# A graph network on one core: the comparison results of the row look-up stored interleaved

**Profile.** The page is one execution under the profiler, slowest core; times in us unless marked ns, Lnnn a source line. Parts: engine busy times, 40 slices in busy tenths (PEclk is TensorE's granted clock), DMA queues, the critical chain, the costliest instruction groups (busy, mean ns, idle before and its releaser), DMA issues.

```text
span 1336.1 us, 27336 instructions
## 1 busy us (share of the span) xinstructions
PE 1281.9 (96%) x9168; PEld 1069.7 (80%) x9168; DVE 1073.8 (80%) x2105; ACT 946.9 (71%) x1913; POOL 955.2 (71%) x992
## 2 busy tenths in 40 slices
PE   7899999999999989799999999999999999999994
PEld 5678877887777767599999888888888888888883
DVE  5777777777877667678888777899999998888885
ACT  2466666666666656477777677788878888888884
POOL 6777777777777772576666771777777777777777
PEclk9899999999999999899999999999999999999998
DMA  5344444444544442467777775776666643333331
GB/s 159 91 97 112 109 117 117 115 97 97 126 98 115 111 101 63 119 165 188 196 190 192 196 194 150 175 189 181 174 180 184 184 119 96 100 102 102 103 97 63
DMA packets 298677, 179.17 MB, mean 134 GB/s; under 512 B 233393, under 2 KB 237819, under 8 KB 298517
## 3 DMA queue, kind: packets, MB, share of 16 engines
q1 hardware_dynamic: 265717, 144.78, 40.4%
q0 software_dynamic: 31424, 30.95, 10.3%
q10 hardware_dynamic: 1396, 1.68, 0.4%
HBM read 120.32 MB, written 60.01 MB: 135 GB/s over the span
## 4 chain that ended last, share of the span: by engine, by line
PE 85%; POOL 6%; issue 3%; DVE 2%; DMA 2%; ACT 1%; SPq 1%; POOLq 0%; DVEq 0%; ACTq 0%
PE psF L861 15%; PE psE L861 10%; PE psM L861 10%; PE psM L854 6%; POOL er L724 5%; PE psF L854 5%; PE psF L875 5%; PE psG L861 4%; PE psG L909 4%; PE psM L934 3%; PE psM L945 3%; PE psE L965 3%; PE psM L936 3%; PE psM L946 3%; PE psG L854 2%
## 5 line engine op out<-in xcount | busy, mean ns | idle before, releaser
L724 POOL DMA_INDIRECT er<-in_x,edges x376 | 369.2, 982 | 114.6 <-issue 113.1
L724 POOL DMA_INDIRECT er<-x_rows,rows x196 | 184.9, 943 | 109.3 <-issue 53.3
L724 POOL DMA_INDIRECT er<-h_rows,rows x196 | 189.9, 969 | 86.3 <-issue 59.4
L808 POOL DMA_INDIRECT out_rows<-held,edges x196 | 193.1, 985 | 59.7 <-issue 59.7
L1832 DVE TENSOR_TENSOR_SCAN psM<-same,psM 64x512 f32<-64x512 f32 x98 | 125.2, 1277 | 10.9 <-DMA inv<-inv_line 4.2
L1771 DVE TENSOR_REDUCE n_var<-held 128x8 f32<-128x512 f32 x98 | 67.0, 684 | 78.9 <-ACT held L1263 75.5
L861 PE MATMUL psM<-bd_c,held 128*128 128x128 f32 x784 | 125.0, 275 | 0.0
L861 PE MATMUL psF<-bd_u,f_U 128*128 128x128 f32 x632 | 122.4, 275 | 0.9 <-issue 0.8
L861 PE MATMUL psF<-bd_c,f_xT 128*128 128x128 f32 x632 | 122.2, 275 | 0.0
L861 PEld LDWEIGHTS psM<-bd_c,held 128*128 128x128 f32 x784 | 108.2, 192 | 9.7 <-DVE held L1783 5.4
L861 PEld LDWEIGHTS psF<-bd_u,f_U 128*128 128x128 f32 x632 | 97.5, 192 | 12.4 <-ACT f_U L1259 7.3
(11 more groups left out here) (238 smaller groups left out, 3642.7 us busy)
## 6 DMA issues: line engine op xcount, KB each, us to landing
xd<-in_x SPq DMA_DIRECT2D x98, 256.0 KB
out_rows<-g_out SPq DMA_DIRECT2D x98, 256.0 KB
held<-src_line SPq DMA_DIRECT2D x49, 256.0 KB, 4.4
x_rows<-held SPq DMA_DIRECT2D x98, 128.0 KB
same<-same_line SPq DMA_DIRECT2D x98, 128.0 KB
inv<-inv_line SPq DMA_DIRECT2D x98, 128.0 KB
h_rows<-late SPq DMA_DIRECT2D x98, 128.0 KB, 2.3
same<-same_line SPq DMA_DIRECT2D x49, 130.0 KB
```

What stands on the lines that cost most here:

```text
L724: pool.indirect_dma_start(into, None, table, bass.IndirectOffsetOnAxis(index, 0)).then_inc(s, 16)
L808: pool.indirect_dma_start(out, bass.IndirectOffsetOnAxis(edges[:, SIDX, t:t + 1], 0), held[:, t * H:(t + 1) * H], None, bounds_check=bound ...
```

**Starting point.**

| | before |
|---|---|
| time, median of 3 runs | 1337.92 us (1336.21 to 1341.29) |
| the profiled execution's own time | 1337.75 us |
| its span in the profile | 1336.1 us |
| TensorE (PE) busy | 1281.9 us, 96% |
| VectorE (DVE) busy | 1073.8 us, 80% |
| ScalarE (ACT) busy | 946.9 us, 71% |
| GpSimd (POOL) busy | 955.2 us, 71% |
| share of TensorE in the chain that ended last | 85% |

**Reference program.**

```python
# x (100000, 64), edges (25000) sorted by dst, fp32
# layer 0
messages = relu(concat([x[dst], x[src], edge_attr]) @ W_m1 + b_m1) @ W_m2 + b_m2
aggregated = segment_sum(messages, dst, N)
updated = relu(concat([x, aggregated]) @ W_u1 + b_u1) @ W_u2 + b_u2
x1 = layernorm(x + layernorm(x + updated) * gamma + beta)
# layer 1, twice: h @ W_s + (segment_sum(h[src], dst, N) * inv_deg) @ W_n + b
out = layernorm(x1 + sage_conv(relu(sage_conv(x1, ...)), ...))
```

**Patch.** The tile `l_step` holds, for each of two buffers `b`, the results of the comparisons `a` = 0 and 1 of `n` = 512 sources. Before, the 512 results of one `a` lie side by side. After, the two results of one source lie side by side, so each comparison writes every second bf16 element, and each matmul of `look1` reads every second one. Sizes, instructions and their order are the same.

```diff
-        l_step = part(2 * EC).bitcast(BF16).rearrange("p (b a n) -> p b a n", b=2, a=2)
+        l_step = part(2 * EC).bitcast(BF16).rearrange("p (b n a) -> p b a n", b=2, a=2)
```

**Estimate beforehand.** The prediction took TensorE to bound the first edge stage. With comparisons kept at 480 ns and matmuls at the same pace, its terms summed to 0, leaving 1338 us, range 1332 to 1350.

**After the run.** The kernel now needs 0.61% more time.

The kernel takes 1346.64 us in the median of 4 runs (1343.43 to 1349.70), against 1337.07 us before (4 runs, 1335.29 to 1341.29): a ratio of 1.0061, 95% interval 1.0038 to 1.0084. The change costs 0.6%, about 9.6 us.

A forecast was written before the change was run, and what follows sets the result against it.

The forecast's parts named there:

- likeliest case: Whole kernel: time within 0.5% of before, staying at 1338 us; chance 0.75.
- TensorE bounds the stage: First edge stage, ending at about 540 us: TensorE busy 100.00 of 100 us between 160 and 360 us, so it bounds.
- A comparison that lost its faster mode could only free GpSimd: First edge stage: losing the comparison's faster mode could only free GpSimd, which was said not to bound this stage.
- The comparison stays at 480 ns: VectorE's 98 look-up comparisons: 480 ns median expected to stay, since no skill condition on the faster mode names the step.
- TensorE reads a 4-byte step at the same pace: Look-up matmuls on TensorE: 0.215 us each for 512 bf16 columns, expected unchanged at a 4-byte step, adding nothing.
- The feared doubling to 1380 us: Look-up matmuls: each of 196 grows by 0.215 us, all 42 us reach the end, 1380 us; chance about one in eight.
- Nothing is added, so 1338 us: Whole kernel: nothing added or taken out, no instruction's duration changed, sum 0, time stays at 1338 us.
- Slower by over 0.5%: Whole kernel: the outcome slower by over 0.5%, given a chance of 0.20.
- 0 to 8 us for a comparison that lost its faster mode: VectorE, first edge stage: a lost mode adds 98 x 0.2 = 20 us of work, mostly hidden; 0 to 8 us at the end.

**Why the prediction held in its range and missed in its likeliest case.**

**The main cause.** The change makes the kernel 0.6% slower (1337.07 to 1346.64 us) because a comparison that writes every second bf16 element keeps GpSimd's gathers of edge rows from finishing while comparisons run back to back on VectorE, and these gathers pace the first stage together with TensorE. The 376 gathers took 378.5 us instead of 369.2, and the last one started at 520.2 us instead of 510.5. With the write alone stepped the kernel took 1346.46 us and the gathers 379.9 us; with the read alone stepped, 1340.00 and 371.5, against 1339.3 us for the kernel before, timed beside them. A reciprocal of 8 elements behind each comparison, in the changed layout, gave all of it back and more: 1334.21 us, gathers 364.9 us, against 1340.01 us.

Over all variants the time follows the sum of these gathers. "Inside" counts, of the 16 bursts of four comparisons, those whose first gather ended ahead of the burst's end:

| what differs from the kernel before | gathers, us | over 1.5 us | inside | against before, us: gathers | time |
|---|---|---|---|---|---|
| both stepped (the change) | 378.5 | 15 | 1 | +9.3 | +9.6 |
| write stepped | 379.9 | 16 | 0 | +10.7 | +7.2 |
| read stepped | 371.5 | 8 | 12 | +2.3 | +0.7 |
| both stepped, not interleaved | 380.1 | 15 | 1 | +10.9 | +9.1 |
| both stepped, reciprocals between | 364.9 | 5 | 15 | -4.3 | -5.8 |
| two-input comparison, plain | 405.9 | 16 | 1 | +36.7 | +33.9 |
| two-input comparison, stepped | 401.3 | 16 | 5 | +32.1 | +32.2 |

(Gathers from one profile each, against 369.2 us; over 1.5 us there 7, inside 12; times are medians, against the kernel before timed with them. A match to the microsecond isn't to be expected: the profiled execution after the change was 5.7 us longer than the one before, the medians 9.6.)

Point by point:

- **TensorE bounds the stage, since it is busy for 100 of 100 us between 160 and 360 us.** True of that stretch, and half the story. Between 360 and 460 us TensorE was busy for 97.39 us before the change and for 91.75 after, and there most of it was lost: comparisons near 365 us came 2.1 us later than before, those near 455 us 9.2 us later. GpSimd showed 76 us in 100 there, which looks like room. But it issued a gather of 0.944 us every 1.25 us, with 0.30 us of issue between two, and that was its full pace: 369.2 us of gathers and 114.6 us idle before them, 113.1 of it issue, fill the 483.5 us from the first gather's start to the last's end. Before the change TensorE already waited 8.4 us for gathered rows, after it 15.0, and 41% of the chain of waits between 380 and 550 us was already gathers.
- **A comparison that lost its faster mode could only free GpSimd, which does not bound this stage.** This is the step that failed. GpSimd's gathers do pace the end of the stage, and the comparisons hold them up: 9.3 us more of gathers, and 9.6 us more of time. The prediction asked what the comparison costs VectorE, and not which engine it keeps waiting. The sign was to be seen: gathers of up to 2.9 us beside a median of 0.944, each at a burst of comparisons.
- **The comparison stays at 480 ns.** Missed by 28 ns (508), though the faster rate was kept: the comparisons of a burst start 0.397 us apart in both layouts, against (2.49 - 0.684) / 3 = 0.602 us with the two-input form. The Trainium skill ("VectorE: DVE Perf Modes", What auto-detection actually checks) has an operation with a single source take a doubled mode that uses two ports if source and destination are in SBUF and their outermost dimensions are both even or equal, which holds here in either layout; the trace agrees. The 98 x 28 ns = 2.7 us on VectorE are not what cost the time: with the reciprocals VectorE was busy for 10.2 us more than before, and the kernel was 5.8 us faster.
- **TensorE reads a 4-byte step at the same pace.** Right within 9 ns a matmul (388 for 379). With the read alone stepped the time was 1.0005 of before (0.9990 to 1.0019), so up to 2.5 us of the loss could still be the read's. The feared doubling to 1380 us did not come; the 0.43 us of an fp32 matmul of 512 columns did not carry over to a bf16 read at the same step.
- **Nothing is added, so 1338 us.** The term that was missing is the gathers' 9.3 us. Slower by over 0.5% had been given a chance of 0.20. That the range of 1332 to 1350 us held the time is luck: the only loss of that size that had been priced was 0 to 8 us for a comparison that lost its faster mode, and the mode was kept.

The Trainium skill ("SBUF — State Buffer", Who interferes with whom) says that VectorE in a mode with two ports and GpSimd lock each other out of a pair of ports that they share, and that the one that comes second waits for a whole instruction. The traces agree as far as it goes: before and after the change, a gather of the first stage takes over 0.5 us more than the median only beside a burst of comparisons, and with a pause between comparisons they slip in. That a stepped write, which moves no start and lengthens an instruction by 28 ns, keeps the gathers out of a burst is what the runs add. It is shown as an effect. What happens at the port in those 28 ns is not shown; that the longer overlap of neighbours (about 111 ns for 83) closes an opening between them is argued only.

The operation ahead of a burst has a part in it too. With the read alone stepped, a gather began at 119.98 us. At its median of 0.944 us it would have ended at 120.92, ahead of the burst at 121.11, but it took 2.12 us:

```profile
120.51 0.68 DVE L1781 TENSOR_TENSOR g_out<-g_r,g_rstd 128x512 f32<-128x512 f32 x1
121.11 1.67 DVE L1878 TENSOR_SCALAR held<-held,l_first 128x512 bf16<-128x512 f32 x4
...
119.98 2.12 POOL L726 DMA_INDIRECT er<-in_x,edges  x1 [0.30 <-issue]
```

Open: the pauses were tried with the interleaved layout alone, so what they would give in the layout before is not known.

**What to carry to other kernels.**

Before an operation on VectorE is priced by its own duration, look at what GpSimd does at that moment: if some of its row gathers are two or three times their median, find the instructions beside them, and count the gathers' period, not their busy share, to see whether they pace the stage. Where it matters, write contiguous results from VectorE's fast operations, and don't let several of them run back to back beside a train of gathers; a short operation between them, here of 8 elements, can be worth more than it costs (5.8 us faster than before in this kernel). A two-input operation with both inputs in SBUF is no way out: with it the kernel took 1373.23 us.

**What the runs showed of the hardware that was not expected.**

- A comparison of 512 fp32 elements that writes bf16 at a step of two elements takes 508 ns instead of 480, at the same rate of starts (0.397 us), and shuts gathers out to the end of a burst: 15, 16 and 15 gathers over 1.5 us for 16 bursts in three kernels, against 7 and 8 with a contiguous write. The first gather beside a burst ended ahead of its end in 1, 0 and 1 of 16 bursts, against 12 and 12.
- Comparisons with two SBUF inputs stretched the gathers, which read their row numbers from SBUF, to as much as 4.3 us. The Trainium skill ("SBUF — State Buffer", Who interferes with whom) has such instructions contend with GpSimd instructions that read SBUF; in a parenthesis it infers that a `tensor_tensor` leaves the generation of descriptors alone. Here, with contiguous results, the first gather beside a burst ended only behind it in 15 of 16 bursts (with stepped results in 11), and the measurement decides.
- A matmul that reads 512 bf16 columns at a step of 4 bytes costs 9 ns more than a contiguous one (388 and 379 ns; four on the chain 0.90 us instead of 0.86).
